# A wavelet gate and a channel-mixing convolution on one core: separate PSUM banks for LH and HL, and the statistics and constants at other places

## The edit

LH and HL get a bank each (259 columns) per block of 128 rows, so the table `sums` is gone and a product of `w_part` has 35 columns. ScalarE squares the two banks of a block straight from PSUM, VectorE adds LH and HL from PSUM with a reduction over the bank (`add_details`), and a bank is free for the next image when `added` counts it; the copies to SBUF (`copy_sd`) and `fold` are gone. ScalarE copies three of the four `h_part` banks in place of two, VectorE one. The order of VectorE's and ScalarE's work within an image changes as shown. All constants are loaded right behind the first two images. In the second half the third Newton operation and the first half of `split_r` come one pair of tiles sooner; at the end the last variance, its Newton steps and its spread come just ahead of the last two tiles of the step before, VectorE does two of the last ReLUs, and the last step's stores go batch by batch.

```diff
...
@@ -337,16 +329,15 @@
             for i in range(PB):
                 for h in range(2):
                     load_image(i, i, h)
-            sp.dma_start(sums[:].rearrange("p q f s n -> p (q f s n)"), c_bands[:, nb:nb + ns]).then_inc(sums_in, 16)
-
-            def load_constants(n):
+
+            def load_constants():
                 tables = ((up_w[:], c_up), (rows_f[:], c_rows), (mean_sel[:], c_mean), (spread_in, c_spread),
                           (minus_low[:], c_low), (w_t[:], bass.AP(conv_wt.tensor, 0, [[0, 2], [C, C], [1, C]])),
                           (b_col[:], bass.AP(conv_b.tensor, 0, [[0, 2], [1, C], [1, 1]])),
                           (lnw_col[:], bass.AP(ln_w.tensor, 0, [[0, 2], [1, C], [1, 1]])),
                           (lnb_col[:], bass.AP(ln_b.tensor, 0, [[0, 2], [1, C], [1, 1]])),
                           (b_rows[:], bass.AP(conv_b.tensor, 0, [[0, P], [1, C]])))
-                for dst, src in tables[2 * n:2 * n + 2]:
+                for dst, src in tables:
                     sp.dma_start(dst, src).then_inc(const_in, 16)
             def clear_pads():
...
@@ -376,15 +367,13 @@
                 sp.wait_ge(h_done, NB * (i - PB) + NB)
                 load_image(i, k % PB, 1)
+            load_constants()
+            clear_pads()
             for i in range(PB, 4 * XB):
                 image(0, i, store=i >= M_LAG)
-                if i < PB + NCONST // 2:
-                    load_constants(i - PB)
-                if i == PB + NCONST // 2:
-                    clear_pads()
                 if i == 2 * XB + 1:
                     sp.wait_ge(ready, WREADY)
-                    sp.dma_start(tail_band[:], c_bands[0:TP, nb + ns:]).then_inc(tail_in, 16)
+                    sp.dma_start(tail_band[:], c_bands[0:TP, nb:]).then_inc(tail_in, 16)
             with sp.Fori(4, 4 + NIMG // TIMG) as p:
                 for k in range(XB):
                     image(p, k)
...
@@ -467,9 +456,9 @@
                                z[g * C:(g + 1) * C, u if r >= 0 else 1 - u, t, :]
                                ).then_inc(z_stored[g][b][r % 2], 16)
-            def store_z(step, u, j):
-
-                b, r = j % B, j // B
+            def store_z(step, u, j, last=False):
+
+                b, r = (j // RG, j % RG) if last else (j % B, j // B)
                 if not (isinstance(step, int) and step == 0 and r == 0):
                     stored_before(1, b, step, r - 2)
                     stored_before(0, b, step, r - 3)
...
@@ -506,7 +495,7 @@
             def w_ready(i4, k, blk):
                 if not (isinstance(i4, int) and PB * i4 + k == 0):
-                    pe.wait_ge(sd_done[blk], PB * i4 + k)
+                    pe.wait_ge(added[blk], PB * i4 + k)
             def h_part(s, r, q, k):
@@ -522,12 +511,12 @@
             def w_part(s, r, v, k):
                 rows, at = slice(HB * r, HB * r + HB), HB // 2 * r
-                blk, q, f = v // 2, 2 * (v % 2) + k // 2, k % 2
+                blk, f = v // 2, v % 2
                 for c in range(2):
-                    last = nc.tensor.matmul(w_bank(v)[HB * c:HB * c + HB, :, HB * (k // 2) + at:HB * (k // 2) + at + QW],
-                                            hfilt[rows, s % 2, q, 1 - f, P * blk + HB * c:P * blk + HB * c + HB],
-                                            sums[rows, q, f, :, at:at + QW], start=(r == 0 and k == 0),
-                                            stop=(r == 1 and k == 3), skip_group_check=True)
+                    last = nc.tensor.matmul(w_bank(v)[HB * c:HB * c + HB, HB * k + at:HB * k + at + QW],
+                                            hfilt[rows, s % 2, k, 1 - f, P * blk + HB * c:P * blk + HB * c + HB],
+                                            bands[rows, k, f, at:at + QW], start=(r == 0 and k == 0),
+                                            stop=(r == 1 and k == NB - 1), skip_group_check=True)
                 return last
             def upper(i4, s, n):
@@ -578,7 +567,6 @@
                     lower(-1, PB - 1, n - LAGS)
             for n in range(4 * NB - LAGS, 4 * NB):
                 lower(-1, PB - 1, n)
-            pe.wait_ge(sums_in, 16)
             for s in range(PB):
                 step(0, s, first=s == 0)
             with pe.Fori(1, NIMG // PB - 1) as p:
...
@@ -735,8 +723,9 @@
             with pe.Fori(2, STEPS - 1) as n:
                 step(n)
             step(STEPS - 1, last=True)
-            variances(STEPS - 1, TPS - 2)
             for k in range(TPS - LAG, TPS, 2):
+                if k == -2:
+                    variances(STEPS - 1, TPS - 2)
                 for part in range(2):
                     if k < 0:
                         spread(STEPS - 2, TPS + k, part)
@@ -758,22 +747,14 @@
                 nc.scalar.copy(hfilt[:, s % 2, q].rearrange("p f n -> p (f n)")[:, 0:n], banks[:, q, 0:n]
                                ).then_inc(h_copied[q], 1)
-            def copy_sd(i4, s, blk):
+            def squares(i4, s, blk):
                 i = XB * i4 + s
                 act.wait_ge(w_done, 4 * i + 2 * blk + 2)
-                if blk == 0 and not (isinstance(i, int) and i < XB):
-                    act.wait_ge(scaled_done, i - XB + 1)
-                nc.scalar.copy(sd[:, s, blk].rearrange("p h s n -> p h (s n)"),
-                               banks[:, 4 + 2 * blk:6 + 2 * blk, 0:2 * HALF]).then_inc(sd_done[blk], 1)
-
-            def squares(i4, s):
-
-                i = XB * i4 + s
-                act.wait_ge(folded, i + 1)
-                if not (isinstance(i, int) and i == 0):
-                    act.wait_ge(energy_done, i)
-                nc.scalar.activation(sq, sd[:, s], ACT.Square, scale=0.5 ** 0.5 / K_GATE).then_inc(sq_done, 1)
+                if blk == 0 and not (isinstance(i, int) and i < 2):
+                    act.wait_ge(energy_done, i - 1)
+                nc.scalar.activation(sq[:, s % 2, blk], banks[:, 4 + 2 * blk:6 + 2 * blk, 0:L], ACT.Square,
+                                     scale=1.0 / K_GATE).then_inc(sq_done[blk], 1)
             def log(i4, s):
@@ -788,7 +769,7 @@
                 i = XB * i4 + s
                 act.wait_ge(log_done, i + 1)
                 if not (isinstance(i, int) and i < 2):
-                    act.wait_ge(m_done, 2 * i - 2)
+                    act.wait_ge(m_done, i - 1)
                 nc.scalar.activation(rec[:, s % 2], logd, ACT.Exp, scale=-1.0).then_inc(rec_done, 1)
             def ago(i4, s, n):
@@ -799,21 +780,18 @@
                 one, two = (not (isinstance(i4, int) and XB * i4 + s < n) for n in (1, 2))
                 ahead = ago(i4 + 1, s, XB - 1)
-                if one:
-                    copy_sd(*ago(i4, s, 1), 1)
-                if two:
-                    squares(*ago(i4, s, 2))
-                if after:
-                    copy_h(*ahead, 1)
-                if after:
-                    copy_h(*ahead, 3)
                 if two:
                     log(*ago(i4, s, 2))
                     exp(*ago(i4, s, 2))
-                copy_sd(i4, s, 0)
+                if one:
+                    squares(*ago(i4, s, 1), 1)
+                if after:
+                    for q in range(1, NB):
+                        copy_h(*ahead, q)
+                squares(i4, s, 0)
             last = NIMG // XB - 1
-            for q in (1, 3):
+            for q in range(1, NB):
                 copy_h(0, 0, q)
             for s in range(XB):
                 step(0, s)
...
@@ -918,21 +895,23 @@
                 nc.vector.tensor_copy(hfilt[:, s % 2, q].rearrange("p f n -> p (f n)")[:, 0:n], banks[:, q, 0:n]
                                       ).then_inc(h_copied[q], 1)
-            def fold(i4, s):
-
-                for done in sd_done:
-                    dve.wait_ge(done, XB * i4 + s + 1)
-                nc.vector.tensor_tensor(sd[:, s, :, 1, :, 0:HALF - P], sd[:, s, :, 0, :, P:HALF],
-                                        sd[:, s, :, 1, :, 0:HALF - P], ALU.add).then_inc(folded, 1)
+            def add_details(i4, s, blk):
+
+                i = XB * i4 + s
+                dve.wait_ge(sq_done[blk], i + 1)
+                if blk == 0 and not (isinstance(i, int) and i < XB):
+                    dve.wait_ge(scaled_done, i - XB + 1)
+                both = banks[:, 4 + 2 * blk:6 + 2 * blk, 0:L].rearrange("p f n -> p n f")
+                nc.vector.reduce_sum(detail[:, s, blk], both, AX.X).then_inc(added[blk], 1)
             def energies(i4, s):
                 i = XB * i4 + s
-                dve.wait_ge(sq_done, i + 1)
+                for done in sq_done:
+                    dve.wait_ge(done, i + 1)
                 if not (isinstance(i, int) and i == 0):
                     dve.wait_ge(resid_done, i)
-                parts = sq.rearrange("p k h s n -> p (k h) s n")
-                nc.vector.tensor_tensor(energy, parts[:, :, 0], parts[:, :, 1], ALU.add).then_inc(energy_done, 1)
```

(150 more changed lines are left out.)

## The program it belongs to

```python
aW, dW = _dwt_last(x)
_, u_LH = _dwt_axis(aW, -2)
u_HL, _ = _dwt_axis(dW, -2)
gm = jnp.sqrt(u_LH ** 2 + u_HL ** 2 + 1e-08)
g = 1.0 / (1.0 + gm ** 2 / _K ** 2)
u_k = x + up(g * u_LH) + up(g * u_HL)
y = jnp.einsum('bchw,oc->bohw', u_k, conv_w) + conv_b[None, :, None, None]
t = jnp.moveaxis(y, 1, -1)
t = (t - mean(t)) / jnp.sqrt(var(t) + _LN_EPS) * ln_w + ln_b
return relu(t)
```

## Baseline

| what | value |
|---|---|
| time before, median of 3 runs | 1744.89 us (1733.73 to 1748.32) |
| the profiled execution: its own time, its span | 1737.12 us, 1735.4 us |
| busy share of the span: PE, DVE, ACT | 92%, 84%, 87% |
| 20 to 100 us: PE, DVE, ACT busy; DMA share, GB/s | 65.11, 48.02, 54.27 of 80.00 us; 0.68, 211 |
| 300 to 500 us: PE, DVE, ACT busy; DMA share, GB/s | 192.97, 178.51, 189.98 of 200.00 us; 0.92, 290 |
| 620 to 660 us: PE, DVE, ACT busy; DMA share, GB/s | 28.77, 16.34, 15.95 of 40.00 us; 0.36, 95 |
| 1000 to 1300 us: PE, DVE, ACT busy; DMA share, GB/s | 285.61, 269.89, 271.48 of 300.00 us; 0.97, 306 |
| 1680 to 1720 us: PE, DVE, ACT busy; DMA share, GB/s | 25.65, 29.39, 26.91 of 40.00 us; 0.73, 196 |
| 100 to 580 us: one log, one exp of 524 columns on ScalarE | 743 ns, 641 ns |
| a TENSOR_REDUCE of the start, 128 x 64 to 128 x 1 | 214 ns |

### One profiled run, no edit

How to read it: one execution, slowest core, us unless ns; L and a number is a source line. 1 busy time by engine, 2 the same in 40 slices (tenths; PEclk the granted TensorE clock), 3 DMA queues, 4 the chain that set the end, 5 groups by cost and what they waited for, 6 DMA issues and landing times.

```text
span 1735.4 us, 143083 instructions
## 1 busy us (share of the span) xinstructions
PE 1588.7 (92%) x58896; PEld 1236.5 (71%) x58896; DVE 1451.1 (84%) x3050; ACT 1506.7 (87%) x2615; POOL 562.8 (32%) x1054
## 2 busy tenths in 40 slices
PE   6899999999999985999999999999999999999993
PEld 6898899999999983566666666666666666666661
DVE  1788888888888853898899889888988898889894
ACT  2799999999999956899889988988899899889893
POOL 0000000000000001355555554555555555555555
PEclk9899999999999988999999999999999999999996
DMA  6799999999999944899999999999999999999995
GB/s 193 219 292 281 290 294 292 295 288 293 285 292 284 290 122 130 244 307 306 308 302 309 309 304 291 321 302 308 309 302 298 321 304 304 310 305 309 308 295 146
DMA packets 310479, 488.59 MB, mean 282 GB/s; under 512 B 36520, under 2 KB 242344, under 8 KB 310440
## 3 DMA queue, kind: packets, MB, share of 16 engines
q1 hardware_dynamic: 260232, 351.54, 68.5%
q0 software_dynamic: 50208, 136.52, 21.9%
HBM read 317.25 MB, written 170.66 MB: 281 GB/s over the span
## 4 chain that ended last, share of the span: by engine, by line
PE 37%; DMA 31%; issue 18%; DVE 8%; POOL 2%; POOLq 1%; SPq 1%; DVEq 1%; ACT 0%; ACTq 0%
DMA out_dram<-z 22%; PE banks L516 14%; PE banks L527 10%; DMA y<-in_x_dram 9%; DVE z L1084 3%; PE banks L662 3%; PE banks L675 3%; PE banks L707 2%; POOL out_dram L466 2%; PE banks L690 2%; PE banks L645 2%; DVE z L1027 2%; DVE vr L1050 1%; POOLq L466 1%; PE banks L602 1%
## 5 line engine op out<-in xcount | busy, mean ns | idle before, releaser
L466 POOL DMA_DIRECT2D out_dram<-z x1038 | 556.6, 537 | 501.3 <-DVE z L1027 208.0
L516 PE MATMUL banks<-bands,y 64*64 64x70 f32 x16384 | 476.4, 223 | 43.6 <-DMA y<-in_x_dram 25.1
L516 PEld LDWEIGHTS banks<-bands,y 64*64 64x64 f32 x16384 | 452.4, 134 | 55.4 <-issue 54.9
L527 PE MATMUL banks<-sums,x_rows 64*64 64x70 f32 x16384 | 484.4, 223 | 6.9 <-issue 5.9
L527 PEld LDWEIGHTS banks<-sums,x_rows 64*64 64x64 f32 x16384 | 457.0, 133 | 12.1 <-issue 6.9
L859 ACT ACTIVATE y<-banks,b_scaled,lnw_col 128x512 f32<-128x512 f32 x520 | 414.4, 797 | 0.0
L1084 DVE TENSOR_TENSOR z<-banks,y 128x512 f32<-128x512 f32 x520 | 334.0, 684 | 78.5 <-DMA out_dram<-z 42.9
L855 ACT ACTIVATE y_sq<-banks,b_cent 128x512 f32<-128x512 f32 x520 | 365.5, 703 | 3.0 <-PE banks L675 2.9
L849 ACT ACTIVATE q_sb<-banks,row_w 128x320 f32<-128x320 f32 x520 | 248.8, 538 | 101.4 <-PE banks L645 94.1
L662 PE MATMUL banks<-x_rows,w_cent 64*64 64x512 f32 x2080 | 297.4, 614 | 22.6 <-issue 16.8
L645 PEld LDWEIGHTS banks<-w_cent,m_rows 64*64 64x64 f32 x10400 | 230.4, 134 | 120.7 <-issue 109.7
(11 more groups left out here) (40 smaller groups left out, 1288.3 us busy)
## 6 DMA issues: line engine op xcount, KB each, us to landing
x_rows<-in_x_dram SPq DMA_DIRECT2D x520, 256.0 KB, 5.4
out_dram<-z POOLq DMA_DIRECT2D x1038, 128.0 KB, 4.8
y<-in_x_dram SPq DMA_DIRECT2D x256, 512.0 KB, 5.2
m_scratch<-m_out SPq DMA_DIRECT2D x128, 259.0 KB
m_rows<-m_scratch SPq DMA_DIRECT2D x130, 194.2 KB
m_rows<-m_scratch SPq DMA_DIRECT2D x130, 129.5 KB
x_rows<-in_x_dram SPq DMA_DIRECT2D x8, 192.0 KB
sums<-in_bands_dram SPq DMA_DIRECT2D x1, 536.0 KB, 9.6
```

The lines of the kernel that those rows point to most:

```text
L466: pool.dma_start(out[b, :, bass.ds(low + g, 1), :].rearrange("c h w -> c (h w)"), z[g * C:(g + 1) * C, u if r >= 0 else 1 - u, t, :]).then ...
L516: last = nc.tensor.matmul(h_bank(q)[HB * c:HB * c + HB, :, HB * k + at:HB * k + at + n], x_in[rows, s, k, P * q + HB * c:P * q + HB * c + HB],
L527: last = nc.tensor.matmul(w_bank(v)[HB * c:HB * c + HB, :, HB * (k // 2) + at:HB * (k // 2) + at + QW], hfilt[rows, s % 2, q, 1 - f, P * b ...
```

## Expected

VectorE was to be tightest (4.27 us), with transfers (4.32) and a bank ring (4.35) keeping an image at 4.42 us. 1745 - 17 - 2 - 5 = 1721 us, 8 times in 10 between 1697 and 1749.

## Timing with the edit

Change in run time: +10.6%.

The changed kernel takes 1931.47 us (median of 5 runs, 1915.88 to 1937.14), against 1744.89 us before: ratio 1.1062, 95% interval 1.0998 to 1.1127. The profiled execution took 1917.78 us, with a span of 1916.1 us.

The account below looks back on a forecast made before the run.

Parts of the forecast that it names:

- The reduction: First half, VectorE: a reduction of 518 PSUM values starts 0.61 us from its neighbour; seven operations make 4.27 us.
- TensorE's part: First half, second filter: 64 products and weight loads stay, columns go from 70 to 35; its part shrinks by less than half.
- the ring: First half: product, square, log, exp, square, reduction, product closes each image in 4.35 us, an estimate.
- ten of TensorE's 32 units: The ring's product term in the first half: ten units at about 1.0 us.
- The slower case: First half: two-bank reduction at 0.8 us or more, or ring stalls; 4.75 us, about 1759 us; slower over 1% 0.14.
- its own forecast: First half: 4.42 us per image, 0.15 less over some 115 images, giving 17 us.
- Its own sum for ScalarE before: First half, ScalarE: seven operations sum to 4.32 us after the change, against 4.82 before.
- The second part: Start: constants queued earlier, sums load gone, 0 to 4 us gained; end: about 5 us; earlier 1/sigma almost nothing.

Follow-up runs that it names:

- all edits of order: Changed kernel with store one load sooner, squares and reductions ahead of log, exp and gate, bank copy ahead of gate products: 1748.01 us, ratio 1.0046.

## Review

### Why the prediction was wrong

**The main cause.** The prediction said 1721 us, faster; it was 1931.47, 10.6% slower. The loss is in the order in which the changed kernel puts its work on ScalarE and VectorE, not in the price of any operation. With every operation of the first half of the changed kernel kept, and only the order of the squares, reductions, bank copy and gate products changed and the store issued one load sooner, the time fell from 1.106 to 1.005 of the kernel before (1748.01 us on a chip where that takes 1740.29). The reductions that free TensorE's banks stood behind log, exp and gate products of another image, and behind a wait for a store; an image took 6.12 us instead of 4.59. The Trainium skill says on its page PSUM — Partial Sum Buffer, section Engine vs sequencer instructions, that the queues of ScalarE, VectorE and GpSimd are strictly first in, first out; the traces agree: a VectorE reduction whose square had started at 319.91 us began at 322.45, behind a product that had waited 1.69 us for a store.

```profile
319.91 0.58 ACT L756 ACTIVATE y_sq<-banks 128x518 f32<-128x518 f32 x1
321.22 0.70 DVE L933 TENSOR_TENSOR m_out<-scaled,rec 128x518 f32<-128x518 f32 x1 [1.69 <-DMA m_scratch<-m_out]
...
322.45 0.69 DVE L905 TENSOR_REDUCE z<-banks 128x259 f32<-128x518 f32 x1
```

**The reduction was priced rightly.** The prediction took a reduction of 518 PSUM values for one more operation 0.61 us from its neighbour, and seven of them for 4.27 us. It takes 695 ns beside 681 for the copy of a 512-column bank, and independent ones start 0.60 to 0.61 us apart. The Trainium skill, VectorE: DVE Perf Modes, section The perf-mode tier table, gives `tensor_reduce` only the slowest mode and the copies from PSUM at most twice that; here the two cost the same per value.

**TensorE's part did not shrink.** The prediction let the second filter's part shrink, by less than half, with its columns going from 70 to 35. It did not: in unbroken stretches four records come every 0.06 us either way (the trace holds two for each product). The kernel before with 70 columns in both filters:

```profile
300.50 0.23 PE L527 MATMUL banks<-sums,x_rows 64*64 64x70 f32 x2
300.52 0.25 PE L516 MATMUL banks<-bands,y 64*64 64x70 f32 x2
300.56 0.22 PE L527 MATMUL banks<-sums,x_rows 64*64 64x70 f32 x2
```

The kernel with all edits of order, 35 columns in the second:

```profile
307.58 0.24 PE L516 MATMUL banks<-bands,x_rows 64*64 64x35 f32 x2
307.63 0.23 PE L505 MATMUL banks<-bands,y 64*64 64x70 f32 x2
307.64 0.24 PE L516 MATMUL banks<-bands,x_rows 64*64 64x35 f32 x2
```

Where TensorE makes products of the second filter alone, 46 records took 0.78 us up to the next group in both kernels (308.62 to 309.40 us before, 308.48 to 309.26 with all edits of order). The weight loads stayed at 64 x 64, one for each product. The Trainium skill, TensorE: Matmul & The Clock Gate, section Back-to-back issue gap, says that in a stream of load and product pairs both set the spacing; that fits, though no run here changed the loads alone.

**The step that failed: the ring.** The prediction did see that a bank would come free only after a square and a reduction in series, and closed the ring at 4.35 us: product 1.0 (ten of TensorE's 32 units), square 0.6, log 0.8, exp 0.6, square 0.65, reduction 0.7. In one image of the changed kernel that waits for no store it is 5.07 us: in the same terms 1.62, 0.50, 0.82, 0.55, 0.74 and 0.84. The term that was mis-sized is the product, by 0.62 of the 0.72 us: 1.0 counted on a second filter that shrinks, while ten units, 40 products, are 1.2 us already at the spacing above (an estimate), and 1.62 us pass from the first product into the freed bank to the square of the next full one. With the store wait taken away, a whole image took 5.16 us, so this ring was worth some 0.57 us an image over the 4.59 of before.

**The wait that was not seen.** The prediction had no term for a store. The product that refills `m_out` was moved from near the end of VectorE's image to second place, without moving the store that it depends on. The store takes 4.61 us from issue to landing in one image, and the product waited for a store 60 times in 98 images, 71.6 us. With the store issued one load sooner and nothing else changed, the kernel fell from 1931.47 to 1800.32 us. With the reductions and the second square moved ahead alone, and the store as it was, it took 1794.43 us. The two causes overlap: the store sooner brought the ratio from 1.106 to 1.038, the release first to 1.034, both together to 1.021.

**A third of the same kind.** With both edits TensorE still waited 0.62 us an image for the bank copy of the first filter, queued behind two gate products; putting the copy ahead of them brought 1.021 to 1.005. What is left then, 4.72 us an image against 4.59, is VectorE's queue: two of its seven operations start 0.83 and 0.84 us after the one before them, in place of 0.61, one behind the gate product whose input it overwrites and one behind a square.

**The slower case was named and far too small.** The prediction gave 1759 us for a ring that adds stalls, 0.33 us an image over its own forecast. It took the sum of each engine's work (VectorE 4.27 us, ScalarE 4.32 us, transfers 4.32 us) for the period that the engines would reach. Its own sum for ScalarE before, 4.82 us, is longer than the period before, 4.57, since the shown durations overlap: in the changed kernel a square shown with 0.60 us and the log behind it start 0.50 us apart. And it did not write down what each queue's head waits for in the new order.

**The second part was right.** Constants ahead, 1/sigma sooner and the tail were given 7 us. Alone on the kernel before they gave 0.26% (0.01% to 0.51%), about 4.5 us, from the second half. At the start 2 us had been counted; the constants ahead alone showed no gain there (the last bank copy started 2.2 us later), and the load of the sums left out was not measured by itself.

### What to carry to other kernels

When a change reorders work on an engine that takes its queue in order, write down for each operation that frees a buffer what stands ahead of it and what that waits for, and add up the closed ring; the spacings of one engine's operations, added up, only bound the period from below. An operation that frees a bank or a buffer which another engine needs goes ahead of work that nobody waits for, and a product moved earlier needs the store or load that frees its target moved earlier too. Two operations of which the second waits for the first are best not neighbours in a full queue. Halving the columns of a product whose weights are loaded anew each time may give no time at all: read the spacing in an unbroken stretch first.

### What the runs showed of the hardware

The granted clock of TensorE, with levels of 1.2 and 2.4 GHz, was 0.90 to 0.93 in the five stretches read of the changed kernel from 100 to 800 us, so part of the time was spent at the lower level; TensorE had waited 119.9 us of 600 there for the reduction, up to 2.7 us at once. With the store one load sooner it still waited 60.6 us of 500, never more than 0.7 us at once, and the granted clock from 100 to 640 us was 1.00. With the release first and the store as it was, it waited 75.9 us of 500 for the bank copy, up to 2.0 us at once, and the clock was 0.99 from 100 to 300 us and 1.00 from 300 to 640. Both edits change the order of work alone, so the lower clock came with the waits that either of them takes away; its own share of the loss was not measured apart. An estimate: of the 0.96 us an image that the store sooner took away, 0.73 are the waits for the store themselves (71.6 us in 98 images), which leaves 0.23 for the clock at most, if each of these waits added its whole length.

VectorE starts independent operations of 512 to 524 columns 0.60 to 0.62 us apart, though each is shown as busy for about 0.69. Where the second waits for the first it is 0.81 us in the kernel before (303.18 to 303.99 us) and 0.82 in the one with all edits of order.
